# Later issue of the layer-1 weight, row and expert-up loads in a fused two-layer transformer kernel

## The edit

The `l1` and `rows` loads wait for the fifth relu tile; `b2` is issued behind the last expert-up load. The five expert-up loads wait for later steps than before. On ScalarE the two steps that read `l1` and `rows` (`wo_mean`, `gate_consts`) stand behind the seventh relu (`up.6`) in place of the fourth (`up.3`). The lists of the other engines are unchanged.

```diff
     "act": """
     softmax.0 xT.0 softmax.1 xT.2 PT.0 PT.1 x1T.0 up.0 up.1 up.2
-    up.3 wo_mean gate_consts up.4 up.5 x1T.2 up.6 up.7 wo_turn x1T.3 compose.0 up.8 compose.1 b2_high up.9 y2T.0 up.10 up.11 keep_scale.0
+    up.3 up.4 up.5 x1T.2 up.6 wo_mean gate_consts up.7 wo_turn x1T.3 compose.0 up.8 compose.1 b2_high up.9 y2T.0 up.10 up.11 keep_scale.0
...
                 sp.dma_start(stage[:, at].bitcast(I32), d_q[:, at]).then_inc(ld_q[i], 16)
+
+            sp.wait_ge(hid_r, 5)
             sp.dma_start(l1[:], d_l1).then_inc(ld_l1, 16)
             sp.dma_start(rows[:].rearrange("p a d -> p (a d)"), d_rows.to_broadcast((P, 2 * D))).then_inc(ld_rows, 16)
-            sp.dma_start(b2[:], d_b2).then_inc(ld_b2, 16)
...
-            for p, step in enumerate(((hid_r, 4), (hid_r, 5), (hid_r, 6), (ffn_ps, 4), (hid_r, 7))):
+            for p, step in enumerate(((hid_r, 6), (ffn_ps, 3), (ffn_ps, 4), (hid_r, 7), (hid_r, 8))):
...
                 sp.dma_start(up_all[:, at], d_mup[:, at]).then_inc(ld_mup, 16)
+            sp.dma_start(b2[:], d_b2).then_inc(ld_b2, 16)
```

## The computation

```python
x = layernorm(x + attn(x))            # energy = xT x over 512 tokens, softmax, 256x256
x = layernorm(x + L0_ffn(x))          # 4-bit weights 256->1024->256, relu, plus rank-16 terms, bias b_down
x = layernorm(x + L1_attn(x))         # shift matrix, gate, norm, key/value, scan over time, output matrix
x = layernorm(x + L1_ffn(x))          # 2 shared and 8 expert units (256->128->256, gelu), top-2 gates

def L0_ffn(x1):
    w_up = ((q_up - 7.5) * scale_up).T
    x2 = relu(x1 @ w_up + b_up + x1 @ a_up @ bb_up)
    w_dn = ((q_dn - 7.5) * scale_dn).T
    return x2 @ w_dn + b_down + x2 @ a_dn @ bb_dn

def L1_attn(x):
    g = sigmoid(gate)
    x_shift = roll(x, -T // 2) @ W_shift.T * g + x * (1 - g)
    x_norm = layernorm(x_shift) * ln_gamma + ln_beta
    k, v = x_norm @ W_key.T, x_norm @ W_value.T
    states = scan(state * w + exp(-u * sigmoid(k)) * v)
    return states @ W_output.T
```

## Baseline

| quantity | value |
|---|---|
| runs, median (lowest to highest) | 101.04 us (96.8 to 107.55) |
| the profiled execution, its own time | 97.09 us |
| its span on the slowest core (core 6) | 95.5 us |
| spans of the 8 cores | 93.1 to 95.5 us |
| TensorE matmul busy | 85.6 us (90%) |
| VectorE, ScalarE, GpSimd busy | 51.1, 29.0, 22.4 us |
| start of the first eight relus of the first block | 21.04, 21.91, 22.77, 23.63, 27.48, 28.35, 32.42, 33.28 us |
| `l1` issued, time to landing | 6.95 us, 16.3 us |
| `rows` issued, time to landing | 7.64 us, 16.5 us |
| first expert-up load issued, end of the last one's issue | 24.19 us, 33.29 us |

### Its profile

One profiled execution on the slowest core, in us unless ns is written; L12 is line 12 of the kernel. 1 busy time (PEld: TensorE's weight loads), 2 busy tenths in 40 slices (PEclk: granted clock), 3 DMA queues, 4 the chain that ended last, 5 costly groups with the idle time before them and its releaser, 6 DMA issues.

```text
span 95.5 us, 1937 instructions; the slowest of 8 cores (93.1 to 95.5 us)
## 1 busy us (share of the span) xinstructions
PE 85.6 (90%) x507; PEld 69.7 (73%) x507; DVE 51.1 (54%) x133; ACT 29.0 (30%) x70; POOL 22.4 (24%) x41
## 2 busy tenths in 40 slices
PE   3879989989999999999999998999998999999500
PEld 1237949768687878799888866999996987788300
DVE  0000498898789703006825013668034878789971
ACT  3100450115732230351125336042265027820000
POOL 5110000405799900033451100072100020000040
PEclk9999999999999999999999999999999999999985
DMA  0969999997407540004033430000000000000003
GB/s 18 258 123 254 376 371 319 319 281 156 95 15 204 124 111 10 0 3 110 7 103 110 115 111 1 0 0 3 0 7 0 0 0 0 0 0 7 3 0 110
DMA packets 3345, 8.89 MB, mean 93 GB/s; under 512 B 429, under 2 KB 839, under 8 KB 2951
## 3 DMA queue, kind: packets, MB, share of 16 engines
q1 hardware_dynamic: 3191, 8.69, 32.6%
q10 hardware_dynamic: 144, 0.08, 0.3%
HBM read 8.50 MB, written 0.26 MB: 92 GB/s over the span
## 4 chain that ended last, share of the span: by engine, by line
PE 66%; DVE 12%; issue 9%; DMA 6%; ACT 2%; DVEq 1%; POOLq 1%; POOL 1%; SPq 0%; ACTq 0%
PE D L908 14%; PE U L897 11%; DMA x<-d_x 6%; PE M L897 5%; PE M L953 4%; DVE x L773 4%; PE D L1032 3%; PE T L807 3%; PE M L1010 3%; PE M L859 2%; PE M L832 2%; PE T L1032 2%; PE U L1032 2%; PE M L961 2%; PE M L837 2%
## 5 line engine op out<-in xcount | busy, mean ns | idle before, releaser
L409 POOL TENSOR_TENSOR rstd<-mv,mhalf 128x1 f32<-128x1 f32 (+1 forms) x11 | 7.3, 663 | 57.1 <-DVE mv L619 56.9
L908 PE MATMUL D<-dn_w,r 128*128 128x256 f32 x64 | 15.9, 380 | 0.3 <-ACT r L487 0.3
L908 PEld LDWEIGHTS D<-dn_w,r 128*128 128x128 f32 x64 | 11.8, 190 | 2.1 <-issue 0.7
L897 PE MATMUL U<-x1T,up_w 128*128 128x256 f32 x44 | 11.4, 388 | 0.2 <-DVE x1T L560 0.2
L897 PEld LDWEIGHTS U<-x1T,up_w 128*128 128x128 f32 x44 | 8.0, 190 | 2.3 <-issue 1.4
L487 ACT ACTIVATE r<-U,cols 128x256 f32<-128x256 f32 x11 | 5.2, 474 | 10.1 <-PE U L897 10.1
L587 DVE SCALAR_TENSOR_TENSOR stage<-stage 128x512 f32<-128x512 int32 x8 | 7.5, 941 | 0.0
L897 PE MATMUL M<-x1T,up_w 128*128 128x256 f32 x20 | 5.3, 386 | 0.0
L832 PE MATMUL M<-x 128*128 128x256 f32 x8 | 4.1, 667 | 1.1 <-DMA x<-d_x 1.1
L570 DVE COPY g<-M 128x128 f32<-128x128 f32 x1 | 0.3, 292 | 8.2 <-PE M L832 8.2
L683 DVE TENSOR_TENSOR kvn<-M,kvn 128x256 f32<-128x256 f32 x2 | 0.8, 424 | 7.0 <-PE M L975 7.0
(11 more groups left out here) (184 smaller groups left out, 172.7 us busy)
## 6 DMA issues: line engine op xcount, KB each, us to landing
stage<-d_q SPq DMA_DIRECT2D x3, 1024.0 KB, 12.2
mup<-d_moe_up SPq DMA_DIRECT2D x5, 256.0 KB, 2.8
mdn<-d_moe_dn SPq DMA_DIRECT2D x5, 256.0 KB, 2.7
stage<-d_q SPq DMA_DIRECT2D x2, 512.0 KB, 7.1
l<-d_l SPq DMA_DIRECT2D x1, 520.0 KB, 16.3
x<-d_x SPq DMA_DIRECT2D x2, 256.0 KB, 4.5
late<-d_lora SPq DMA_DIRECT2D x4, 64.0 KB, 4.7
rows<-d_rows SPq DMA_DIRECT2D x1, 256.0 KB, 16.5
```

The costliest lines, as they stand in the source:

```text
L409: g.tensor_tensor(rstd[n][:, at], mv[n][:, at, 1], mhalf[:, 0:at.stop - at.start], ALU.pow).then_inc(ln_r[n], 1)
L897: op = mm(u_bank(n), up_w[:, t, k * P:(k + 1) * P], x1T[:, t, half(h)], start=t == 0, stop=t == DT - 1, skip_group_check=True)
L908: return mm(presum(2, 2 * h + c), rbuf[n % RING][:, tok(c)], dn_w[:, k, :], start=k == 0 and (c == 0 or h == 1), stop=k == HT - 1, skip_gr ...
```

## Expected

TensorE, gapless from 20 us, was taken as the bound; two waits summing to about 1.0 us on the profiled 97.09 gave about 98.1 us, set at 98.5 us for run scatter, range 96.5 to 102.5.

## Measured

The changed kernel took 100.78 us as the median of six runs (99.34 to 111.92), and the kernel before took 99.0 us as the median of six run beside it.

A forecast was written before the change was run, and what follows sets the result against it.

The forecast's parts named there:

- two short waits on TensorE: At wo_turn, about 0.7 us for the centred output matrix, and at compose.0, 0.2 to 0.5 us more; sum about 1.0 us.
- No gain from freeing the codes' loads: TensorE's stretch from 20 us: no step waits for codes, so moving l1 and rows from behind them gains zero.
- The strong way to the other side: Less load contention brings VectorE work before the first relu 2 to 3 us forward: about 95 us; faster by over 2%, 0.12.
- The wait at `wo_turn`: GpSimd's two bias adds (1.86 us), then centring (0.92), end near 35.7 us; wo_turn, ready at 34.9, waits about 0.7.
- the landing itself: l1 and rows, issued near 28.0 us, land near 32 and 33 us, judged by expert-up loads (2.8 us for 256 KB).
- The wait at `compose.0`: Last expert-up load, behind the later eighth relu, lands near 38.2 us; compose.0, shifted to about 38.0, waits 0.2 to 0.5 more.
- Carried to the end: A gapless TensorE carries the summed delay of about 1.0 us through to the kernel's end.

## Looking back

### Why the prediction was right or wrong

The forecast was a change within 2%, most likely 1 us slower, from two short waits on TensorE. The way was right and the size was not: the kernel is 3.8% slower, about 3.7 us. Two steps failed: the wait for the centred output matrix was priced at 0.7 us and took 1.2 to 3.6, and the clock that TensorE loses behind the longer of these waits was not in the sum at all. That the median of 100.78 us lies inside the stated 96.5 to 102.5 us says little, as that range had been widened for the scatter of the runs.

**The main cause.** The load of `rows` (gate and bias rows, 256 KB) is issued behind the 520 KB of layer-1 weights once the fifth relu is done, and lands 4.8 to 7.2 us later. GpSimd's list has two bias adds, which read `rows`, ahead of the centring of the output matrix, which does not. So TensorE waits 1.2 to 3.6 us for the centred matrix at `wo_turn`, the step that transposes it, in a stretch where it had no gap before. Where the wait was 1.2 to 1.6 us, on six cores, the first block grew by 1.4 to 1.7 us; on core 6, with the wait of 3.6 us and the low clock behind it, it grew by 5.2, and the slowest core sets the time. With `rows` alone issued early again the ratio fell from 1.038 to 1.008; with all loads late but the centring ahead of the bias adds (and ScalarE's gate constants later) it fell to 1.013. The Trainium skill, DMA: Bandwidth & Descriptors, section Queues, rings and completion order, says that on each DMA engine the descriptors of a ring are consumed in ring order; that agrees with the time from issue to landing, 4.8 to 7.2 us behind the layer-1 weights and 3.3 to 5.3 us with these taken out from ahead of `rows`.

**No gain from freeing the codes' loads: held.** The prediction put this at zero because no step waited for codes on that stretch. The first `up` matmul starts between 17.6 and 19.8 us over the cores before and between 16.7 and 20.0 after. The strong way to the other side, a front 2 to 3 us earlier on the slowest core and a time near 95 us, did not come: 99.34 us was the fastest run. Core 6 did begin 2.8 us earlier in the profiled execution, but this start scatters by 2.0 to 3.3 us over the cores of every profiled kernel, and the latest one hardly moved. With the layer-1 weights alone late the kernel took 1.005 times the time before, so they gave nothing back either.

**The wait at `wo_turn`: right place, mis-sized term.** The chain (bias adds, then centring, from the landing of `rows`) was the right one, and was forecast to cost 0.7 us. It cost 1.5 us on a typical core and 3.6 on the slowest. The bias adds took 1.40 us and not the 1.86 of the kernel before, and the centring 0.92 as forecast, so the steps themselves weren't too short in the sum. On core 0 it is a sum of small errors: `rows` is issued at 27.72 us, TensorE is free 6.5 us later and `wo_turn` starts 8.0 us later, where the prediction had 6.9 and 7.7 us behind an issue at 28.0; the landing itself, 5.1 us, was as forecast. On core 6 it is the landing, forecast at about 5 us behind the issue: it took 7.24, and an expert-up load in the same stretch took 7.2 too, where 2.8 had been the measure. That measure came from loads that had the queue almost to themselves, and was used for three transfers queued together. No row led from 2.8 us for one load to 5 us for `rows` behind the layer-1 weights, so that it came out on six cores (4.8 to 5.2 us) is in part luck.

**The clock: missing from the sum.** The prediction carried each wait to the end at its own length. On cores 6 and 7 the granted clock fell behind the wait, to 0.55 in 36 to 38 us on core 6, and eight matmuls took 3.60 us instead of 1.89 (3.33 on core 7). Ten matmuls on zeros put in the idle time kept the clock at 1.00 on every core and brought the ratio from 1.038 (1.035 to 1.041) to 1.025 (1.016 to 1.034) with the same late loads. The Trainium skill, TensorE: Matmul & The Clock Gate, section HAM oscillation — how this bites in real kernels, describes this case: a wait for a load that sends the array back to its low clock, so that the next matmuls start cold. The traces agree, with 0.55 behind a wait of 3.6 us and 0.50 behind one of 2.2 us.

**The wait at `compose.0`: right mechanism, hidden.** `compose.0` multiplies the expert-up weights by the output matrix. Its wait was forecast at 0.2 to 0.5 us, for the last expert-up load behind the later eighth relu. In the changed kernel it isn't there, since the longer wait ahead of it covers it. It shows when that one is removed: 0.7 to 1.3 us with `rows` early, and 0.7 to 1.1 us, ratio 1.013, with the expert-up loads alone late. Uncovered, it is about the 1.0 us that the forecast had summed from both waits: 0.7 us at `wo_turn`, and the rest of the same delay at `compose.0`. With 1.2 us or more at `wo_turn` nothing of that rest is left.

**Carried to the end: held.** From the first to the last `up` matmul of the first block core 6 took 5.2 us more, which is the wait and the slow clock, and from the first `up` matmul to the end of its span it took 5.1 us more (80.8 against 75.7); nothing later gave it back.

**What stays open.** With the layer-1 weights alone late the ratio is 1.005, and no wait above 0.3 us accounts for it in the profile. Why cores 6 and 7 had `rows` at 7.2 and 5.9 us while cores 0 to 5 had it at 4.8 to 5.2 isn't settled: core 6's DMA engines were busy 0.85 of 28 to 30 us and moved only 112 GB/s, against 0.61 and 230 GB/s on core 3. The traces give a hint. Take the cores in pairs, 0 and 1, 2 and 3, and so on, in the three profiled executions that have `rows` late behind late layer-1 weights (the changed kernel, the one with the centring ahead of the bias adds and the one with the ten matmuls). Where the two cores of a pair issued `rows` 1.5 to 3.0 us apart, both had it after 4.6 to 5.5 us (six pairs); where they issued it less than 1 us apart, at least one of the two had it only after 5.7 to 7.3 us (six pairs), and the two longest times, 7.2 and 7.3 us, stand in the two pairs that were closest, 0.06 and 0.36 us apart. These times count from each core's own start. Cores of different pairs that issued together don't show it: core 3 issued within 0.3 us of core 6 and had `rows` after 4.8 us. It is an observation and not shown to be the cause, since no run changed which cores load at the same time.

### What to carry to other kernels

Before a load is moved later, follow every step that stands behind its readers in each engine's list, not only the readers: an in-order list hands the wait to steps that don't touch the data. Price the landing from a stretch in which as much is queued, and from the slowest core. On an engine that runs without a gap, ask of each new wait whether the clock survives it, since the matmuls behind it may cost more on top (1.7 us behind a wait of 3.6 us here). And when a long wait goes, look for the shorter one that it hid.

### What the runs showed of the hardware that had not been expected

- Behind TensorE waits of 2.2, 3.1 and 3.6 us in this stretch the granted clock fell to about half; behind those of 1.2 to 1.9 us it stayed at 1.00. Ten matmuls on zeros, 2.32 us, in a hold of 3.0 us kept it at 1.00. The low clock made eight matmuls take 3.33 and 3.60 us instead of 1.89, and 32 smaller ones 3.25 us instead of 1.99.
- One transfer of 256 KB took from 2.8 us (an expert-up load before, median of core 6) to 7.2 us (the same load after) from issue to landing, by what was queued with it and by the core. The two longest times of `rows`, 7.2 and 7.3 us, fell on pairs of cores that issued it within 0.4 us of each other; no run shows that this is the cause.
